# Unsplit keys and queries, half the weight pieces in part 1, and two sums that stay apart

## The chip, the cores and the metric

The kernel runs on one core of one Trainium2 chip. Its time is the device time of one execution in microseconds. The kernel before took 3178.27 us as the median of three runs (3177.66 to 3180.22).

## What is computed

One transformer layer on x of 8 sequences, 1024 tokens, 512 features, all in 32-bit numbers. The first half is latent attention with 16 heads (32 plain and 16 rotary features each), the second a gated feed forward whose weights and inputs are rounded block by block to a 4-bit grid:

```
x = x + attention(layernorm(x));  x = x + ffn(layernorm(x))
attention: c_q = x W_DQ; Qc = c_q W_UQ; Qr = rope(c_q W_QR)
           c_kv = x W_DKV; Kc = c_kv W_UK; V = c_kv W_UV; Kr = rope(x W_KR), one for all heads
           scores = clip([Qc,Qr].[Kc,Kr], -80, 80), causal; softmax(scores/sqrt(48)) V W_O
ffn: fp4(silu(fp4(x) fp4(w_gate)^T) * (fp4(x) fp4(w_up)^T)) fp4(w_down)^T
     fp4: per block of 16, scale = max|.|/6, nearest of 0,.5,1,1.5,2,3,4,6
```

## The kernel before

Precise products are made of rounded parts: a number is split into hi (rounded to the matrix engine's format) and lo (the rest), and hi.hi + hi.lo + lo.hi is summed. The kernel has three parts with a barrier between them, and every engine's program is written out by hand with counted semaphores.

Part 1 (`projections`) takes 16 half sequences of 512 tokens (`body(n, b, half, last)`). Each passes a list of units (`UNITS1`, L113) through a ring of four PSUM slots: C (both latents), KR (rotary keys), X0 and X1 (transposed, normalised x of the next half), K0, K1, Q0, Q1 (keys and queries), R0, R1 (rotary queries, once straight and once with neighbours exchanged), V0, V1. PE fills a slot, ACT rounds or copies it, DVE takes the rest. For keys and queries ACT writes hi and DVE lo (L442); for the rotary units DVE multiplies with cosine and sine (L424 to L429), POOL adds (L285), ACT rounds (L334), POOL subtracts (L288). DVE starts a body with the statistics of the next half's x (L348), which POOL turns into deviations (L266) and DVE into normalised x behind C (L362, tile sb_xhat). SP issues every DMA in order: next x (L209), rotary keys (L238), keys and queries, hi and lo (L244), rotary queries (L247), V (L250).

Part 2 (`attention`) takes 32 groups of four heads, each in twelve steps of 128 keys against up to 512 queries (`STEPS`, L520): four steps for the first half of the queries (512, 384, 256, 128 wide), eight for the second. In step k PE makes score(k+1), five rounds of products (L988), and then weigh(k-1): the probabilities with V (L1003) and with ones for the denominator (L1016). ACT takes the exponentials in two pairs of heads (L788), DVE clips (L839, L847). Score(k+1) needs the first pair of exp(k). Four of the steps (`SUMS`, L526) don't go through the ones matrix one by one: DVE adds their probabilities in two pairs (`add_up`, L857), adds the two sums once more (`add_sums`, L887), and PE sends the total through at the last step. Between its clips DVE also works off one piece of the feed forward's weights per group (nine operations on 528 columns, L911 to L960, with one product on ACT, L815) and the normalisation of both halves (`turn`, `invert`, `turn_back`, `normalise`, L864 to L879). SP stores the piece of the group before, loads the next group (k, q hi and lo, qr, kr, v) and a piece, and stores results.

Part 3 (`feed_forward`) is not touched. Its first weight rows are loaded at the end of part 2.

Of the kernel before, what the change touches and what calls it, by code (L numbers as in the profile page):

```python
# [18 lines left out]
F32 = mybir.dt.float32  # L19
# [25 lines left out]
def rope_tables():  # L45

    inv = np.power(np.float32(10000.0), -np.arange(0, DR, 2, dtype=np.float32) / np.float32(DR)).astype(np.float32)
    ang = np.arange(S, dtype=np.float32)[:, None] * inv
    cos, sin = np.cos(ang).T, np.sin(ang).T
    c = np.repeat(cos, 2, axis=0)  # L50
    s = np.repeat(sin, 2, axis=0)
    s[0::2] *= -1.0
    return np.ascontiguousarray(np.stack([np.tile(c, (P // DR, 1)), np.tile(s, (P // DR, 1))]).astype(np.float32))
# [59 lines left out]
UNITS1 = ["C", "KR", "X0", "X1", "K0", "K1", "Q0", "Q1", "R0", "R1", "V0", "V1"]  # L113
UNITS1_LAST = [u for u in UNITS1 if u[0] != "X"]
HI1 = ["C", "X0", "X1", "K0", "K1", "Q0", "Q1", "V0", "V1"]
# [3 lines left out]
def projections(nc, t, B):  # L119
    with ExitStack() as ctx:  # L120
# [8 lines left out]
        NW = O_QR + 512  # L129
# [3 lines left out]
        kr_raw = sb("kr_raw", [P, DC, DR])  # L133
        ident = sb("ident", [P, P])
# [11 lines left out]
        cos_sin = sb("cos_sin", [P, 2, S])  # L146
        turned = sb("turned", [P, 3, 2, BANK])

        kq_out = sb("kq_out", [P, 2, 2, 2, 4, BANK])
# [3 lines left out]
        w_raw = v_out.rearrange("p a b c -> p (a b c)")[:, 0:NW]  # L153

# [13 lines left out]
        ps_free = sem("p1_ps_free")  # L168
# [5 lines left out]
        stored = [sem(f"stored{h}") for h in range(2)]  # L174

        x_v = t["x"].rearrange("b (h u s p) d -> b h u p s d", h=2, u=2, p=P)
        kq_v = t["kq"].rearrange("k s (b m i) p t -> k s b (i p) m t", m=GROUPS, i=NI)
        rq_v = t["rq"].rearrange("s (b m i) r t -> s b (i r) m t", m=2, i=8)
# [6 lines left out]
        def units_of(last):  # L185
            return UNITS1_LAST if last else UNITS1

# [18 lines left out]
        def _(sp):  # L206
# [16 lines left out]
            sp.dma_start(w_raw[:, O_QR:O_QR + 256], t["W_QR"]).then_inc(s_w, 16)  # L223
            sp.dma_start(cos_sin[:], t["rope"].rearrange("k p t -> p k t")).then_inc(s_rope, 16)
            sp.wait_ge(xin_free, 2)
            load_x(0, 1)

            def body(n, b, half, last):
                units = units_of(last)
# [5 lines left out]
                sp.wait_ge(rope_lo, n * 3 + 3 + 1)  # L235
# [12 lines left out]
                sp.wait_ge(ps_free, unit(n, units.index("V1")) + RING1 + 1)  # L248
# [4 lines left out]
            blocks(sp, body)  # L253
            for h in range(2):
# [3 lines left out]
        def _(pool):  # L258
            pool.memset(mhalf[:], -0.5).then_inc(s_rstd, 1)
            pool.sem_inc(rope_lo, 3)  # L260
# [7 lines left out]
            inverse_deviation(0)  # L268

            def body(n, b, half, last):  # L270
                units = units_of(last)
                if not last:
                    inverse_deviation(n + 1)
                for k, name in enumerate(("KR", "R0", "R1")):
                    if name == "KR":
                        tu = turned[0:DR, k]
                        lo = kr_out[0:DR, half, 1, :]
                        hi = kr_out[0:DR, half, 0, :]
                    else:
                        tu = turned[:, k]  # L280
                        lo = r_out[:, half, 1, k - 1, :]
                        hi = r_out[:, half, 0, k - 1, :]

                    pool.wait_ge(ps_free, unit(n, units.index(name)) + RING1 + 1)
# [1401 lines left out]
```

## Time and profile before

| | |
|---|---|
| median of three runs | 3178.27 us |
| profiled execution, and its span | 3176.54 us, 3174.70 us |
| PE, DVE, ACT, POOL busy in the span | 95%, 84%, 39%, 21% |
| part 1 (first load of part 2) | to 391.66 us |
| part 2 (first score to first matmul of part 3) | 414.47 to 1399.78 us |
| granted TensorE clock, mean | 0.989 |

Times are counted from the start of the span. A matmul's duration in the profile reaches over the start of the next one; the spacing of starts tells what one costs. An idle time stands with the instruction that ended it and the one that released that.

### The profile page before, as it was taken

The page shows a single profiled execution, that of the slowest core. Times are in us where ns is not written, and L with a number is a line of the kernel's source. Part 1 is how long each engine was busy: PE and PEld are TensorE (multiplying, and loading weights), DVE is VectorE, ACT ScalarE, POOL GpSimd, SP SyncE. Part 2 cuts the span into 40 slices and gives each one's busy share as a digit, 9 for nine tenths or more (in the row PEclk, how much of TensorE's full clock was granted, in tenths as well). Part 3 has the DMA queues.
Part 4 walks back from the last instruction along what each step waited for, and adds up shares of the span by engine and source line. Part 5 has one row for each costly group of instructions (what it writes and reads, how often), then busy time and mean ns, then how long its engine had stood idle before and what let it go on. Part 6 is the DMA issues. An engine that isn't in the chain of part 4 may idle for free.

```text
span 3174.7 us, 65118 instructions
## 1 busy us (share of the span) xinstructions
PE 3028.5 (95%) x23276; PEld 2222.8 (70%) x23276; DVE 2666.9 (84%) x4496; ACT 1225.3 (39%) x1833; POOL 656.9 (21%) x632
## 2 busy tenths in 40 slices
PE   7999779999999999989999999999999999999999
PEld 6777634444444444447888888888888888888887
DVE  6777559999999999888888888888888888888886
ACT  3544346666666666652222222222222222222221
POOL 2434300000000000002223323332332232222332
PEclk9999889999999999989999999999999999999999
DMA  6999956665766666651000000000000000000000
GB/s 231 333 341 337 317 163 168 167 182 160 185 174 161 190 163 177 178 169 37 30 31 30 30 30 30 30 30 24 30 27 30 30 30 30 30 30 30 30 24 14
DMA packets 234571, 351.90 MB, mean 111 GB/s; under 512 B 17616, under 2 KB 117840, under 8 KB 234448
## 3 DMA queue, kind: packets, MB, share of 16 engines
q1 hardware_dynamic: 234448, 350.59, 36.3%
q8 instruction: 37, 0.61, 0.1%
q14 instruction: 86, 0.70, 0.1%
HBM read 205.55 MB, written 144.97 MB: 110 GB/s over the span
## 4 chain that ended last, share of the span: by engine, by line
PE 54%; DVE 1%; ACT 0%; issue 0%; POOL 0%; DVEq 0%
PE p_ring L1566 19%; PE p_ring L1594 15%; PE ps_od L1566 11%; PE ps_od L1546 5%; PE p_ring L1584 2%; PE p_ring L1574 1%; DVE sb_wg_lo L1462 0%; PE ps_od L1594 0%; PE p_ring L1546 0%; PE p_ring L1609 0%; DVE sb_fp_tmp L102 0%; DVE sb_wd_lo L1462 0%; DVE sb_h_amax L88 0%; DVE sb_stage L1433 0%; DVE sb_ht_lo L1451 0%
## 5 line engine op out<-in xcount | busy, mean ns | idle before, releaser
L788 ACT ACTIVATE sb_probs<-scores 128x1024 f32<-128x1024 f32 (+3 forms) x768 | 585.8, 812 | 348.9 <-PE scores L988 342.9
L847 DVE TENSOR_SCALAR sb_probs<-sb_probs 128x2048 f32<-128x2048 f32 (+3 forms) x320 | 289.1, 903 | 84.4 <-ACT sb_probs L788 81.3
L1003 PE MATMUL ps_od<-sb_probs,sb_v 128*32 128x512 f32 (+3 forms) x3072 | 328.2, 499 | 11.7 <-DVE sb_probs L847 7.2
L1264 POOL TENSOR_TENSOR sb_stage<-sb_stage,sb_h_inv 128x512 f32<-128x512 f32 (+1 forms) x192 | 210.3, 1095 | 544.4 <-DVE sb_h_inv L94 544.4
L988 PEld LDWEIGHTS scores<-sb_q_hi,sb_k_hi 32*128 32x128 f32 x1536 | 73.8, 182 | 338.7 <-ACT sb_probs L788 273.0
L1566 PE MATMUL p_ring<-sb_wg_hi,sb_xq_hi 128*128 128x512 f32 (+1 forms) x1024 | 295.3, 369 | 0.3 <-DVE sb_wd_lo L1462 0.3
L1566 PE MATMUL p_ring<-sb_wg_lo,sb_xq_hi 128*128 128x512 f32 (+1 forms) x1024 | 290.5, 365 | 0.0
L1566 PE MATMUL p_ring<-sb_wg_hi,sb_xq_lo 128*128 128x512 f32 (+1 forms) x1024 | 289.9, 364 | 0.0
L1594 PE MATMUL p_ring<-sb_wd_hi,sb_ht_hi 128*128 128x512 f32 x693 | 275.9, 398 | 0.0
L1594 PE MATMUL p_ring<-sb_wd_hi,sb_ht_lo 128*128 128x512 f32 x693 | 270.2, 390 | 0.0
L1594 PE MATMUL p_ring<-sb_wd_lo,sb_ht_hi 128*128 128x512 f32 x693 | 269.8, 389 | 0.0
L1270 POOL TENSOR_TENSOR sb_stage<-sb_stage,sb_h_scale 128x512 f32<-128x512 f32 (+1 forms) x192 | 189.7, 988 | 268.1 <-DVE sb_stage L104 268.1
L1330 ACT CAST sb_ht_hi<-p_ring 128x1024 fp32r<-128x1024 f32 (+1 forms) x127 | 94.1, 742 | 378.3 <-PE p_ring L1584 378.3
L988 PE MATMUL scores<-sb_q_hi,sb_k_hi 32*128 32x512 f32 (+3 forms) x1536 | 172.5, 439 | 64.0 <-DMA sb_v<-v 24.3
L839 DVE SCALAR_TENSOR_TENSOR sb_probs<-sb_probs,sb_bound 128x512 f32<-128x512 f32 x256 | 175.4, 685 | 47.8 <-ACT sb_probs L788 47.6
L102 DVE SCALAR_TENSOR_TENSOR sb_fp_tmp<-sb_stage 128x512 f32<-128x512 f32 (+1 forms) x192 | 206.0, 1073 | 6.6
L1247 POOL MEMSET sb_mhalf<- 128x1 f32 x1 | 0.1, 99 | 1007.3 <-POOLq L595 1007.3
L1566 PEld LDWEIGHTS p_ring<-sb_wg_hi,sb_xq_lo 128*128 128x128 f32 x1024 | 189.4, 188 | 21.2
L1566 PEld LDWEIGHTS p_ring<-sb_wg_lo,sb_xq_hi 128*128 128x128 f32 x1024 | 189.0, 188 | 21.1
L1566 PEld LDWEIGHTS p_ring<-sb_wg_hi,sb_xq_hi 128*128 128x128 f32 x1024 | 185.6, 189 | 20.9 <-issue 0.7
L1308 ACT ACTIVATE sb_stage<-sb_stage 128x512 f32<-128x512 f32 (+1 forms) x192 | 114.0, 594 | 208.7 <-POOL sb_stage L1264 208.7
L1016 PE MATMUL ps_od<-sb_probs,sb_ones 128*32 128x512 f32 (+3 forms) x2048 | 186.3, 435 | 4.5 <-DVE sb_added L887 3.9
(183 smaller groups left out, 6685.7 us busy)
## 6 DMA issues: line engine op xcount, KB each, us to landing
kq<-sb_kq_out SPq DMA_DIRECT2D x64, 1024.0 KB, 8.6
sb_xin<-in_L_attn_x_dram SPq DMA_DIRECT2D x32, 512.0 KB, 5.9
rq<-sb_r_out SPq DMA_DIRECT2D x32, 512.0 KB, 6.8
v<-sb_v_out SPq DMA_DIRECT2D x64, 256.0 KB, 6.0
sb_k_hi<-kq SPq DMA_DIRECT2D x32, 512.0 KB
sb_q_hi<-kq SPq DMA_DIRECT2D x32, 512.0 KB
sb_k_lo<-kq SPq DMA_DIRECT2D x32, 512.0 KB
sb_q_lo<-kq SPq DMA_DIRECT2D x32, 512.0 KB
```

The costliest lines, as they stand in the source:

```text
L102: dve.scalar_tensor_tensor(out=tmp, in0=big, scalar=1.5, in1=y, op0=ALU.max, op1=ALU.add).then_inc(sem, 1)
L788: act.activation(probs[:, k % PROBS, 2 * pair:2 * pair + 2, off:BANK], scores[(2 * k + pair) % RING2][:, :, off:BANK], ACT.Exp, scale=SCAL ...
L839: i = dve.scalar_tensor_tensor(out=pr, in0=pr, scalar=P_MIN, in1=bound[:].unsqueeze(1).to_broadcast([P, NI, P]), op0=ALU.max, op1=ALU.min)
L847: i = dve.tensor_scalar(pr, pr, P_MAX, P_MIN, ALU.min, ALU.max)
L988: mm = pe.matmul(scores[(2 * k + i // 2) % RING2][:, i % 2, off:BANK], key[s][rows, keys], query[s][rows, queries], start=(n == 0), stop=( ...
L1003: mm = pe.matmul(ps_o[rows, off:BANK], v_sb[s][:, j, rows], probs[:, k % PROBS, i, off:BANK], start=(j == 0), stop=last)
L1016: mm = pe.matmul(ps_d[DH * i:DH * i + DH, o:BANK], ones[:], src[:, i, o:BANK], start=start, stop=last and n == len(sources) - 1)
L1264: pool.tensor_tensor(x, x, spread(h_inv[:, a // QB:b // QB], (b - a) // QB), ALU.mult).then_inc(h_y, 1)
L1270: pool.tensor_tensor(x, x, spread(h_scale[:, a // QB:b // QB], (b - a) // QB), ALU.mult).then_inc(h_q, 1)
L1546: i = pe.matmul(ps[:, 0, :], at[a][:, g, :], wo[b][:, g, :], start=(g == 0 and a == b == 0), stop=(g == GROUPS - 1 and a == 1))
L1566: i = pe.matmul(ps[:, m, 0:b0 - a0], xt[a][:, c, :], wg[b][:, m, c, a0:b0], start=(c == 0 and a == b == 0), stop=(c == DC - 1 and a == 1))
L1594: i = pe.matmul(ps[:, 0, :], ht[a][:, c, :], wd[b][:, c, :], start=(c == 0 and a == b == 0), stop=(c == FC - 1 and a == 1))
```

## The change

Part 1. Keys and queries are stored once, unsplit (`kq` loses its hi/lo dimension); ACT copies them out and frees the slot, and DVE no longer takes their lo part. C becomes C0 (keys' latent) and C1 (queries'), a slot each. R0 and R1 become one unit R: its two halves hold the even and the odd rotary features, DVE multiplies each with two planes (cosine and a sine) in one operation of 1024 columns, and POOL and ACT work on 1024 columns too. The row statistics move from the head of the next body to behind R; POOL's deviation stands between R's addition and its subtraction. Half of the weight pieces (16 of 32) are worked off here, one in each half sequence, all by DVE, behind X1 (in the last behind KR); SP loads the next piece and stores this one between Q1 and the rotary queries.

Part 2. Raw keys and queries of a group are loaded a group ahead (`load_raw`); ACT rounds them behind exp(2) and exp(3) of the group before (`round_raw`), DVE subtracts at steps 3 and 9 (`rest_of_raw`), and PE's first score of a group waits for both. One piece is worked off in two groups. `add_sums` is gone: each sum goes through the ones matrix by itself, at steps 7 and 9. `turn` of the first half moves from step 3 to 4, `invert` and `turn_back` to 10, `normalise` to 11. SP no longer stores a piece ahead of every load.

```diff
-UNITS1 = ["C", "KR", "X0", "X1", "K0", "K1", "Q0", "Q1", "R0", "R1", "V0", "V1"]
+UNITS1 = ["C0", "C1", "KR", "X0", "X1", "K0", "K1", "Q0", "Q1", "R", "V0", "V1"]
...
                 for k, name in enumerate(("K1", "Q1")):
-                    sp.wait_ge(ps_free, unit(n, units.index(name)) + RING1 + 1)
-                    for s in range(2):
-                        sp.dma_start(kq_v[k, s, b, :, :, cols], kq_out[:, half, k, s]).then_inc(stored[half], 16)
-                sp.wait_ge(rope_lo, n * 3 + 3 + 3)
+                    freed(sp, n, name)
+                    sp.dma_start(kq_v[k, b, :, :, cols], kq_out[:, half, k]).then_inc(stored[half], 16)
+                if not last:
+                    sp.wait_ge(piece_ready, n + 1)
+                    sp.dma_start(piece_in[:], t["w_all"][n + 1]).then_inc(piece_loaded, 16)
+                sp.wait_ge(piece_done, n + 1)
+                sp.dma_start(t["wq_all"][n], piece_y[:]).then_inc(piece_stored, 16)
+                sp.wait_ge(rope_lo, n * 2 + 2 + 2)
                 for s in range(2):
-                    sp.dma_start(rq_v[s, b, :, :, cols], r_out[:, half, s]).then_inc(stored[half], 16)
+                    for c in range(2):
+                        sp.dma_start(rq_v[s, c, b, :, :, cols], r_out[:, half, s, c]).then_inc(stored[half], 16)
...
+                    (freed_last if last else freed)(pool, n, name)
+                    pool.tensor_tensor(a, a, b_, ALU.add).then_inc(rope_sum, 1)
+                    if name == "R" and not is_last(b):
+                        inverse_deviation(n + 2)
+                    pool.wait_ge(rope_hi, n * 2 + k + 1)
+                    pool.tensor_tensor(lo, a, hi, ALU.subtract).then_inc(rope_lo, 1)
...
+                    elif name == "R":
+                        pos = slice(half * BANK, (half + 1) * BANK)
+                        dve.wait_ge(ps_ready, number + 1)
+                        dve.wait_ge(rope_lo, n * 2 + 2)
+                        dve.tensor_tensor(turned[:, 0], ps[:, 0, :].unsqueeze(1).to_broadcast([P, 2, BANK]),
+                                          rope[:, 1:3, pos], ALU.mult)
+                        dve.tensor_tensor(turned[:, 1], ps[:, 1, :].unsqueeze(1).to_broadcast([P, 2, BANK]),
+                                          rope[:, 0:2, pos], ALU.mult).then_inc(dve_free, 1)
+                        if not is_last(b):
+                            row_stats(n + 2)
...
+                    if name == ("KR" if last else "X1"):
+                        dve.wait_ge(piece_loaded, n * 16 + 16)
+                        fp4_scales(dve, piece_in[:], piece_amax[:], piece_scale[:], piece_inv[:], piece_scaled,
+                                   n * SCALES_STEPS)
+                        dve.wait_ge(piece_stored, n * 16 + 16)
+                        dve.tensor_tensor(y, blocks_of(piece_in[:]), spread(piece_inv[:], WP // QB),
+                                          ALU.mult).then_inc(piece_ready, 1)
+                        dve.tensor_scalar(piece_big[:], piece_y[:], MAGIC, None, ALU.mult).then_inc(piece_magic, 1)
+                        fp4_round(dve, piece_y[:], piece_big[:], piece_tmp[:], piece_rounded, n * ROUND_STEPS)
+                        dve.tensor_tensor(y, y, spread(piece_scale[:], WP // QB), ALU.mult).then_inc(piece_done, 1)
...
+            def load_raw(it2, s):
+                g = it2 * 2 + s
+                sp.wait_ge(raw_split, g * 2 + 2)
+                for k in range(2):
+                    sp.dma_start(kq_raw[:, k], t["kq"][k, bass.ds(g * NI, NI)].rearrange("i p t -> (i p) t")
+                                 ).then_inc(raw_loaded, 16)
...
+            def round_raw(it2, s, k):
+                act.wait_ge(raw_loaded, it2 * 64 + (s * 32 + 32))
+                act.copy((k_hi, q_hi)[k][s][:], kq_raw[:, k]).then_inc(raw_rounded, 1)
...
+                    if k in (1, 2) and not last:
+                        round_raw(*following(it2, s), k - 1)
...
+            def rest_of_raw(it2, s, k):
+                dve.wait_ge(raw_rounded, it2 * 4 + (s * 2 + k + 1))
+                dve.tensor_tensor((k_lo, q_lo)[k][s][:], kq_raw[:, k], (k_hi, q_hi)[k][s][:].bitcast(F32),
+                                  ALU.subtract).then_inc(raw_split, 1)
...
                 if k == 0:
                     pe.wait_ge(loaded[s], it2 * LOADS2 + LOADS2)
+                    pe.wait_ge(raw_split, it2 * 4 + (s * 2 + 2 + 2))
...
+                for n, x in enumerate(SUMS):
+                    if k == x[1] + SUM_LAG:
+                        pe.wait_ge(summed, sums(it2, s, n + 1))
+                        sources.append((added[:, n], 0, n == 0))
-                if k == TOTAL_STEP:
-                    pe.wait_ge(total, totals(it2, s) + 2)
-                    sources.append((added[:, 0], 0, False))
```

## Rows read from the trace of the kernel before

**Rows 1.** Windows: length, busy PE, PEld, DVE, ACT, POOL, clock, DMA share, GB/s.

```profile
100.00:375.00 275.00, 268.93 (x1244) 216.62 (x1242) 208.19 (x334) 131.59 (x173) 107.40 (x86) 1.00 0.96 332
440.00:1380.00 940.00, 887.09 (x12628) 421.77 (x12620) 859.76 (x1270) 608.27 (x836) 0.00 (x0) 1.00 0.63 171
```

**Rows 2.** Waits of PE, part 1: total idle us, times, longest.

```profile
PE p_ring L458 <- DVE sb_xhat L362: 18.5, 16, 10.2
```

**Rows 3.** Timeline of PE, part 1: start, duration, instruction, [idle before].

```profile
198.25 0.40 PE L468 MATMUL p_ring<-sb_w_hi,sb_c_hi 128*128 128x512 f32 x1
...
201.05 0.40 PE L468 MATMUL p_ring<-sb_xt_hi,sb_w_hi 128*128 128x512 f32 x1
...
356.05 0.40 PE L468 MATMUL p_ring<-sb_xt_hi,sb_w_hi 128*128 128x512 f32 x1
```

**Rows 4.** Groups, part 1: count | busy us, mean ns | idle before.

```profile
L442 DVE TENSOR_TENSOR sb_kq_out<-p_ring,sb_kq_out 128x1024 f32<-128x1024 f32 x64 | 76.9, 1223 | 7.5 <-ACT sb_kq_out L324 4.1 <-DVE sb_xt_lo L373 3.2
...
L324 ACT CAST sb_kq_out<-p_ring 128x1024 fp32r<-128x1024 f32 x64 | 64.8, 1012 | 19.0 <-PE p_ring L468 19.0
L285 POOL TENSOR_TENSOR sb_turned<-sb_turned 128x512 f32<-128x512 f32 (+1 forms) x48 | 62.0, 1292 | 132.6 <-DVE sb_turned L425 77.2 <-DVE sb_turned L429 55.4
```

**Rows 5.** Window of one group, the piece's tile alone: columns as in rows 1.

```profile
917.40:947.71 30.31, 3.36 (x5) 0.65 (x1) 1.00 0.66 175
```

**Rows 6.** The page's costliest groups: DVE's rounding in part 3.

```profile
L102 DVE SCALAR_TENSOR_TENSOR sb_fp_tmp<-sb_stage 128x512 f32<-128x512 f32 (+1 forms) x192 | 206.0, 1073 | 6.6
```

**Rows 7.** Timeline of SP, part 1: issues of DMAs.

```profile
205.95 1.71 SPq L247 DMA_DIRECT2D rq<-sb_r_out  x2
207.90 5.29 SPq L250 DMA_DIRECT2D v<-sb_v_out  x4
213.82 2.03 SPq L209 DMA_DIRECT2D sb_xin<-in_L_attn_x_dram  x2
...
391.66 0.36 SPq L695 DMA_DIRECT2D sb_k_hi<-kq  x1
```

**Rows 8.** The page's DMA issues: count, KB each, median us to landing.

```profile
kq<-sb_kq_out SPq DMA_DIRECT2D x64, 1024.0 KB, 8.6
sb_xin<-in_L_attn_x_dram SPq DMA_DIRECT2D x32, 512.0 KB, 5.9
```

**Rows 9.** Timeline of PE at the start of part 2.

```profile
414.47 0.80 PE L988 MATMUL scores<-sb_q_hi,sb_k_hi 32*128 32x512 f32 x4 [19.79 <-DMA sb_v<-v]
```

**Rows 10.** Timeline of DVE at first and last group of part 2.

```profile
431.27 1.23 DVE L847 TENSOR_SCALAR sb_probs<-sb_probs 128x2048 f32<-128x2048 f32 x1 [3.11 <-ACT sb_probs L788]
...
1373.18 1.23 DVE L847 TENSOR_SCALAR sb_probs<-sb_probs 128x2048 f32<-128x2048 f32 x1 [1.31 <-ACT sb_probs L788]
```

**Rows 11.** Timeline of PE in one group of part 2.

```profile
919.05 0.50 PE L988 MATMUL scores<-sb_q_hi,sb_k_hi 32*128 32x512 f32 x4 [0.55 <-ACT sb_probs L788]
...
927.79 1.07 PE L1003 MATMUL ps_od<-sb_probs,sb_v 128*32 128x512 f32 x8
928.79 0.39 PE L988 MATMUL scores<-sb_q_hi,sb_k_hi 32*128 32x256 f32 x4
...
929.87 1.07 PE L1003 MATMUL ps_od<-sb_probs,sb_v 128*32 128x512 f32 x8 [0.22 <-DVE sb_probs L847]
930.75 1.04 PE L1016 MATMUL ps_od<-sb_probs,sb_ones 128*32 128x512 f32 x8
...
936.58 0.45 PE L988 MATMUL scores<-sb_q_hi,sb_k_hi 32*128 32x384 f32 x4
...
938.35 1.04 PE L1016 MATMUL ps_od<-sb_added,sb_ones 128*32 128x512 f32 x8
939.33 0.39 PE L988 MATMUL scores<-sb_q_hi,sb_k_hi 32*128 32x256 f32 x4
```

**Rows 12.** Waits of PE in part 2 for a load.

```profile
PE scores L988 <- DMA sb_v<-v: 4.5, 7, 1.1
```

**Rows 13.** Timeline of SP at the end of part 2.

```profile
1397.01 0.34 SPq L715 DMA_DIRECT2D wq_all<-sb_w_piece  x1
```

More of the change, by code:

```diff
@@ L186, in units_of, with freed, freed_last @@
             return UNITS1_LAST if last else UNITS1
+        def freed(eng, n, name):
+            if name in FREED_BY_ACT:
+                eng.wait_ge(act_free, (n + 1) * len(FREED_BY_ACT) + (FREED_BY_ACT.index(name) + 1))
+            else:
+                eng.wait_ge(dve_free, (n + 1) * len(FREED_BY_DVE) + (FREED_BY_DVE.index(name) + 1))
+        def freed_last(eng, n, name):
+            names = [u for u in FREED_BY_DVE if u[0] != "X"]
+            eng.wait_ge(dve_free, (n + 1) * len(FREED_BY_DVE) + (names.index(name) + 1))
         def slot(units, u):
@@ L403, in body @@
                 his = [u for u in HI1 if u in units]
-                if not last:
-                    row_stats(n + 1)
-                dve.wait_ge(stored[half], b * STORES1 + STORES1)
                 for name in units:
@@ L475, in body @@
                 units = units_of(last)
-                his = [u for u in HI1 if u in units]
-                for name in units:
-                    number = unit(n, units.index(name))
+                for place, name in enumerate(units):
+                    number = unit(n, place)
                     ps = ring[slot(units, name)]
+                    if place >= RING1:
+                        before = units[place - RING1]
+                        (freed_last if last and before in FREED_BY_DVE else freed)(pe, n, before)
+                    else:
+                        freed(pe, n - 1, UNITS1[place - RING1])
                     if name[0] == "X":
@@ L493, in body @@
                     elif name[0] in "KQ":
-                        if name == "K0":
-                            pe.wait_ge(ps_free, unit(n, units.index("C")) + RING1 + 1)
+                        if name in ("K0", "Q0"):
+                            (freed_last if last else freed)(pe, n, "C0" if name == "K0" else "C1")
                         off, c = (O_UK, ckv) if name[0] == "K" else (O_UQ, cq)
@@ L630, in attention @@
         w_inv = sb("w_inv", [P, WP // QB])
-        w_loaded = [sem(f"w_loaded{s}") for s in range(2)]
+        w_loaded = sem("w_loaded2")
         w_scaled = sem("w_scaled")
@@ L727, in body @@
                 if not first:
-                    before = (it2, 0) if s == 1 else (it2 - 1, 1)
-                    store_piece(*before)
                     if not last:
@@ L733, in body @@
                         load(*following(it2, s))
-                    store(*before, 1)
+                    store(*preceding(it2, s), 1)
+                if s == 0:
+                    if not (isinstance(it2, int) and it2 == G2 - 1):
+                        sp.wait_ge(w_y, it2 + 1)
+                        load_piece(it2 + 1)
+                else:
+                    store_piece(it2)
+                if not (isinstance(it2, int) and it2 == G2 - 1):
+                    load_raw(it2 + 1, s)
                 if last:
@@ L742, in body @@
                     ahead.load_tile(sp, 0, 1)
-                    for h in range(2):
-                        sp.wait_ge(w_stored[h], 16 * G2)
                     for n in range(PREP_SLOTS):
@@ L749, in _ @@
             groups(sp, body)
-            store_piece(G2 - 1, 1)
-            for h in range(2):
-                sp.wait_ge(w_stored[h], 16 * (G2 + 1))
+            sp.wait_ge(w_stored, 16 * (G2 + 1))
             for h in range(HALF):
@@ L943, in body @@
-                        dve.wait_ge(w_magic, piece + 1)
-                        dve.tensor_scalar(w_bits, w_bits, EXPONENT, TOP_MANTISSA, ALU.bitwise_and,
-                                          ALU.bitwise_or).then_inc(w_rounded, 1)
+                        add_up(it2, s, 1, 1)
                     elif k == 9:
-                        add_sums(it2, s, 0)
-                        own(dve, w_rounded, rounded + 1)
-                        dve.scalar_tensor_tensor(out=w_tmp[:], in0=w_big[:], scalar=1.5, in1=w_all, op0=ALU.max,
-                                                 op1=ALU.add).then_inc(w_rounded, 1)
+                        if not last:
+                            rest_of_raw(*following(it2, s), 1)
@@ L951, in body @@
                     elif k == 10:
[L952 to L955 removed]
+                        invert(it2, s, 0)
+                        turn_back(it2, s, 0)
                     elif k == 11:
+                        normalise(it2, s, 0)
@@ L1016, in weigh @@
                         mm = pe.matmul(ps_d[DH * i:DH * i + DH, o:BANK], ones[:], src[:, i, o:BANK], start=start,
-                                       stop=last and n == len(sources) - 1)
+                                       stop=last)
                 mm.then_inc(pv_done, 1)
```

309 lines of the change are left out of this document (159 added, 150 removed).

## The prediction

> **What bounds the kernel now.** I read the page's slices first (three parts: projections, attention, feed forward, of which the change touches the first two), then the windows of each part, then the waits of the engine that looks full, then its timeline. In part 1 PE is counted busy for 269 of 275 us, DVE for 208, and the DMA engines are 96% busy at 332 GB/s [rows 1]. PE sets the pace: the twelve matmuls of V take 201.05 - 198.25 = 2.80 us, 0.233 each, and the 84 of a half batch 19.6 us of a period of (356.05 - 201.05)/7 = 22.14 us [rows 3]. Its one repeated wait there is for sb_xhat: 18.5 us in 16 times, 10.2 of them once at the start, so 8.3/15 = 0.55 us in each half [rows 2]. Nothing on PE waits for DMA. In part 2 PE is counted busy 94%, DVE 91%, ACT 65% [rows 1], and one group takes (1373.18 - 431.27)/31 = 30.38 us [rows 10]. Which of the two full engines holds the other must be read from PE's steps, score(k+1) and then weigh(k-1). PE's idle time is only 52.9 us in 940, 1.7 us a group [rows 1]. In the step after a short weigh it waits 0.55 us for the exponential of its own last score, and once 0.22 us for a clip by DVE [rows 11]. So PE and the loop score, exponential, next score hold the group; DVE holds only small pieces of it.
>
> **Part 1: PE.** R0 and R1 become one R: 6 of 84 matmuls go, 6 x 0.233 = 1.40 us a half. The latents are made in two units, so what stands ahead of the normalisation is a rounding and a subtraction of 512 columns instead of 1024. These take 1.01 us on ACT and 1.22 on DVE now [rows 4]; half of that comes 1.1 us sooner, more than the wait of 0.55, which goes. The half batch falls to 22.14 - 1.95 = 20.19 us.
>
> **Part 1: what lies beside it.** DVE is busy 208.19/275 x 22.14 = 16.8 us of a half now. It loses four subtractions of keys and queries, 4 x 1.22 = 4.9 us [rows 4], and gains a weight piece: five operations on the piece's tile take 3.36 us in a group of part 2, 0.67 each [rows 5]; the other five (three on 33 numbers, the bit mask, the product with MAGIC, which was ACT's) lie between 0 and 0.67 each. I take 2.0 with the waits between dependent operations: 5.4 in all. DVE then has 17.3 of 20.2 us, and 18.6 at the upper bound: covered. The row statistics only change place. POOL takes 1.29 us for 512 columns [rows 4]; two such pairs become one pair of 1024, 2.58 each as I estimate, the same sum. ACT loses nothing and has the casts of the old R in one. DMA moves 332 GB/s x 22.14 us = 7.35 MB a half; 2.1 MB of the low parts go and 0.54 MB of the piece (in and out) come, so 5.8 MB in 20.2 us, 287 GB/s.
>
> SP's queue needs more care, because its order closes a ring: x lands, DVE takes the statistics behind R, POOL computes the deviation ahead of R's subtraction, SP stores R, then v, then loads x again. Now x is issued 213.82 - 205.95 = 7.9 us after the R store [rows 7]; R's store becomes four DMAs of half the size, which I price alike. The second x load is issued 1.0 later and lands after 5.9 [rows 7, 8]. Behind it stand two statistics and their gathering (about 1.9, priced as 512 columns like the subtractions), the deviation (at most 1.3, as any POOL operation here) and the subtraction, 2.6. Sum 20.6 against 20.2. The 5.9 was measured at a DMA share of 0.96; with fewer bytes I take it as short enough and the ring as not binding, and keep 0 to +6 us (15 x 0.4). The piece's two DMAs stand ahead of R's store, whose data comes later than the piece, so they cost SP nothing.
>
> In part 3, where POOL works beside it, the two-input rounding step of 512 columns takes DVE 1.07 us [rows 6], against 0.67 for the like in part 2 [rows 5], where POOL does nothing [rows 1]. Four such steps, 1.6 us a half, stay within DVE's 2.9 spare. By the Trainium skill ("SBUF — State Buffer", Who interferes with whom) a DVE operation with two SBUF inputs and a POOL operation that reads SBUF lock one another out for a whole instruction; the piece now lies beside POOL's subtraction of the rope keys. By that rule R and the normalisation behind it come up to 1.3 us later, some 0.3 beyond their cover, 15 x 0.3 = 4.5 us; the sum would be 3162 by the rule and 3158 by the row.
>
> Part 1 gains 15 x 1.95 = 29.3 us. Its last half and the way to the first load of part 2 take 391.66 - 356.05 = 35.6 us [rows 3, 7]: PE's six matmuls go (-1.4), but the piece now stands ahead of R on DVE and R's wide addition, cast and subtraction lie in a row behind it (+1.4, an estimate from the widths). I take 0, bounds -3 and +3.
>
> **First load.** From the first load to the first score 414.47 - 391.66 = 22.8 us pass, to the landing of v [rows 7, 9]. One group's keys and queries are 1.05 MB less; at 332 GB/s that is 3.2 us; I take -3. The two casts on ACT (1.0 each) and two subtractions on DVE (1.2 each) run while qr, kr and v still come; without that cover +2.2.
>
> **Part 2, the loop: slower.** Four matmuls with ones for one sum take 939.33 - 938.35 = 0.98 us [rows 11]. One set is needed now, behind weigh(11). After the change there are two, behind weigh(7) and weigh(9). Step by step: behind weigh(9) +0.98. Behind weigh(7) weigh alone takes 1.00 and weigh with ones behind it 0.88 (927.79 to 928.79, 929.87 to 930.75) [rows 11], so 0.88 + 0.98 - 1.00 = +0.86. The step that loses the set lasts 939.33 - 936.58 = 2.75 now; its score takes 1.09, and then the next score still waits for the exponential of 768 columns, 1.0 as after the same score at 927.79. So it falls only to 2.09, -0.66. Net +1.18 us of PE time a group. Against it stand waits that lose their cause: 0.22 for the clip at 929.87, since DVE has less to do ahead of it, and 4.5/31 = 0.15 for a late load [rows 12], since a group loads 2 MB less behind its start. That leaves +0.81; if all the rest of PE's idle time went too (1.7 - 0.55 - 0.22 - 0.15 = 0.78), +0.03. I take +0.45, between the two: 31 x 0.45 = +14 us, bounds 0 and 31 x 1.18 = 37.
>
> DVE in a group loses the two additions of sums (2.4) and half a piece (2.7), and gains two subtractions of 1.2 [rows 4]: 2.7 us less, and since DVE isn't what holds the group, this buys only the waits above. ACT gains two casts of 1.0 and loses half a product of 0.65 [rows 5]; it is idle 35% of a group, 10.6 us, and the casts stand behind exp(2) and exp(3), where PE has two weighs with ones to do. Without this cover they would cost 2 us a group. New waits: PE's first score of a group waits for the second subtraction, which stands on DVE where an addition of equal length stands now, two steps earlier; behind the score PE has weigh(10), so a late split would stop the whole group. Turning the first half's denominators moves past two clips, where PE needs that bank only at step 7; the normalisation and its store move to the group's end, where SP has only loads that wait for the same end.
>
> **End of part 2.** SP issues the last piece's store at 1397.01, its last DMA there [rows 13]. DVE's last steps lose two additions (2.4) and three operations of the piece (2.0), and gain the late normalisation; PE gains 1.8, and W_O's load now waits behind the piece's end. I take -2, bounds -4 and +1. Part 3 is untouched.
>
> **Sum.** -29.3 + 0 - 3 + 14 - 2 = -20.3. The profiled execution took 3176.54 us (3174.70 span and 1.84 around it), so 3156.2; the median of the three runs lies 1.7 above it: 3158.
>
> **Rivals.** (A) The sums cost nothing: DVE's 91% is the true bound of part 2, its 2.7 us less set PE's waits free, and the loop stays at 30.4: 3158 - 14 = 3144. For it speaks DVE's share, against it that PE's steps show few waits for DVE. (B) The ring of x or the pieces on DVE hold part 1 at 21.2 us a half instead of 20.2: 15 us back, 3173. For it speaks the ring's 20.6, against it the lighter DMA load. (C) Slower than before: the casts of raw keys and queries stand on ACT ahead of exp(3), their loads are issued only after the split of the group before, about 8 us earlier, and if they land later, ACT, PE and DVE stand still once a group. 512 KB land in 5.9 us, 1 MB stores in 8.6 [rows 8]. With 0.7 us of slack it decides from 8.7 us on, and eats the 20 us gain at 8.7 + 20/31 = 9.4; at 10 us it costs 31 x 1.3 = 40: 3198. Against it: nothing else is queued then. (D) DMA, not PE, paces part 1, and it keeps its 22.1: 3187. Against it: the bytes fall by a fifth.
>
> **How the numbers follow.** Forecast 0.55 (3148 to 3168), A 0.17, B 0.14, C 0.08, D 0.06. Less than 0.2% (6.4 us) can't be told from no change here. Faster by more: the forecast, A and over half of B's spread, 0.80; within it: the rest of B and half of D, 0.10; slower: C and half of D, 0.10. The range 3136 to 3176 takes in A and B.
>
> **What would show it.** Part 1: a half of 20.2 us, no wait for sb_xhat on PE, DMA under 0.9. Part 2: a group of 30.8 us, matmuls with sums 0.98 each twice a group, ACT's exp(3) not waiting for a raw load. If the group is under 30.4, A holds; if a half is over 21, B; a wait of ACT for a DMA names C.

## The result, and the profile after

The changed kernel takes 3169.62 us (median of 11, 3168.64 to 3172.80), the kernel before 3177.76 in the same runs: a ratio of 0.9975, 95% interval 0.9966 to 0.9984. The direction was forecast and the time lies in the stated range, but the gain is 8.1 us instead of about 20: the step that was to bring most of it, the shorter half of part 1, came only in part. Rival B, with the price of a half of 21.2 us, lies nearest.

The windows of the changed kernel, columns as in [rows 1]; the last one holds ten whole halves of part 1:

```profile
100.00:375.00 275.00, 247.71 (x1153) 199.22 (x1152) 232.17 (x391) 131.14 (x171) 106.46 (x65) 0.97 0.83 274
440.00:1380.00 940.00, 894.13 (x12684) 423.53 (x12676) 794.93 (x1112) 644.47 (x866) 0.00 (x0) 1.00 0.49 126
116.12:327.21 211.09, 201.90 (x940) 162.58 (x941) 193.03 (x331) 105.68 (x140) 83.60 (x50) 1.00 0.85 280
```

The first window makes part 1 look emptier than it is, as its last 18 us already lie behind part 1. Over the ten halves PE is busy 96% and DVE 91%, which is 193.03/10 = 19.3 us of a half. In part 2 PE is a little fuller and DVE 65 us emptier.

The wait that was to go, of PE for the normalised x in part 1 (total, times, longest; against [rows 2]):

```profile
PE p_ring L498 <- DVE sb_xhat L396: 23.4, 15, 10.6
```

The timeline of PE, two sets of transposes behind that wait, ten halves apart (against [rows 3]):

```profile
116.12 2.00 PE L498 MATMUL p_ring<-sb_ident,sb_xhat 128*128 128x128 f32 x16 [0.90 <-DVE sb_xhat L396]
...
327.21 1.98 PE L498 MATMUL p_ring<-sb_ident,sb_xhat 128*128 128x128 f32 x16 [1.00 <-DVE sb_xhat L396]
```

One wait of 10.6 us at the start is as before; the other 14 are (23.4 - 10.6)/14 = 0.91 us each, where 0.55 was. A half takes (327.21 - 116.12)/10 = 21.11 us: 1.03 less than before, not 1.95.

The milestones. The timeline of SP, its first load of part 2 (against [rows 7]):

```profile
374.43 0.84 SPq L741 DMA_DIRECT2D sb_kq_raw<-kq  x2
```

The timeline of PE, its first score (against [rows 9]):

```profile
395.64 0.80 PE L1063 MATMUL scores<-sb_q_hi,sb_k_hi 32*128 32x512 f32 x4 [18.90 <-DMA sb_v<-v]
```

The timeline of DVE, the same clip of the first and the last group (against [rows 10]):

```profile
413.06 1.23 DVE L908 TENSOR_SCALAR sb_probs<-sb_probs 128x2048 f32<-128x2048 f32 x1 [3.09 <-ACT sb_probs L845]
...
1367.76 1.23 DVE L908 TENSOR_SCALAR sb_probs<-sb_probs 128x2048 f32<-128x2048 f32 x1 [1.15 <-ACT sb_probs L845]
```

| stretch of the profiled execution | before | after | change | forecast |
|---|---|---|---|---|
| part 1, to the first load | 391.66 | 374.43 | -17.2 | -29.3 |
| first load to first score | 22.81 | 21.21 | -1.6 | -3 |
| first score to the clip in group 1 | 16.80 | 17.42 | +0.6 | 0 |
| 31 groups of part 2 | 941.91 | 954.70 | +12.8 | +14 |
| from there to part 3's first matmul | 26.60 | 25.79 | -0.8 | -2 |
| part 3 | 1774.92 | 1777.05 | +2.1 | 0 |
| span | 3174.70 | 3170.6 | -4.1 | -20.3 |

Part 3's code is the same. In the profiled executions of the kernels below it lasts from 1773.3 to 1778.4 us, so its +2.1 is scatter. The profile is also that of the slowest of the eleven runs (3172.80), so the median's gain of 8.1 is the better figure. Of the 12 us that are missing, part 1 alone misses 12.

### The profile page after: what moved, and what is told of

It reads as the page before. It is cut to its first block, busy times and chain, and to the rows that moved or that the text cites. A ratio compares the mean times of both kernels' runs of the same rounds, so it can differ in the third digit from the quotient of the medians.

```text
span 3170.6 us, 65004 instructions
## 1 busy us (share of the span) xinstructions
PE 3027.9 (95%) x23436; PEld 2215.5 (70%) x23436; DVE 2652.8 (84%) x4432; ACT 1272.6 (40%) x1881; POOL 652.1 (21%) x600
## 4 chain that ended last, share of the span: by engine, by line
PE 55%; DVE 1%; ACT 0%; issue 0%; POOL 0%; DVEq 0%
PE p_ring L1642 19%; PE p_ring L1670 15%; PE ps_od L1642 11%; PE ps_od L1622 5%; PE p_ring L1660 2%; PE p_ring L1650 1%; PE ps_od L1670 0%; PE p_ring L1622 0%; DVE sb_wg_lo L1538 0%; PE p_ring L1685 0%; DVE sb_fp_tmp L102 0%; DVE sb_wd_lo L1538 0%; DVE sb_h_amax L88 0%; DVE sb_stage L1509 0%; PE ps_od L1685 0%
## 5 line engine op out<-in xcount | busy, mean ns | idle before, releaser
L1642 PEld LDWEIGHTS p_ring<-sb_wg_lo,sb_xq_hi 128*128 128x128 f32 x1024 | 189.1, 188 | 21.1
```

Source lines behind the costliest of these rows:

```text
L1642: i = pe.matmul(ps[:, m, 0:b0 - a0], xt[a][:, c, :], wg[b][:, m, c, a0:b0], start=(c == 0 and a == b == 0), stop=(c == DC - 1 and a == 1))
```

## Experiments

Two questions: what holds a half at 21.1 us, and is it really PE that the loop of part 2 pays with? All times are medians of 4 to 11 runs; the ratio is to the kernel before on the same chip.

| kernel | time, us | ratio, 95% interval | a half, us | a group, us |
|---|---|---|---|---|
| changed kernel | 3169.62 | 0.9975 [0.9966, 0.9984] | 21.13 | 30.80 |
| e1_keys_cast_early | 3161.52 | 0.9949 [0.9935, 0.9962] | 20.57 | |
| e2_rope_cast_late | 3179.15 | 1.0001 [0.9992, 1.0010] | 21.79 | |
| e3_no_piece_part1 | 3151.05 | 0.9915 [0.9901, 0.9928] | 19.91 | |
| e4_sums_joined | 3172.49 | 0.9983 [0.9974, 0.9992] | 21.08 | 30.81 |
| e5_joined_splits_early | 3133.86 | 0.9853 [0.9837, 0.9868] | 21.07 | 29.55 |
| e6_pool_apart | 3150.07 | 0.9908 [0.9893, 0.9923] | 19.91 | |
| e7_before_sums_apart | 3205.64 | 1.0092 [1.0077, 1.0106] | | 31.22 |
| e8_both | 3113.16 | 0.9793 [0.9779, 0.9806] | 19.91 | 29.54 |
| e9_stores_reordered | 3165.89 | 0.9966 [0.9954, 0.9978] | 21.09 | |
| e10_pool_keys_apart | 3150.67 | 0.9920 [0.9907, 0.9934] | 20.04 | |
| e11_splits_early_apart | 3169.90 | 0.9979 [0.9970, 0.9988] | 21.08 | 30.78 |

A half is the mean distance of SP's loads of x over nine or ten halves (22.14 before), a group the distance of the clips as in the table above, over 31.

### Part 1: what holds the half

First where DVE's time went. Its groups in part 1 of the changed kernel (count | busy us, mean ns | idle before):

```profile
L396 DVE TENSOR_SCALAR sb_xhat<-sb_xin,sb_moments,sb_rstd 128x512 f32<-128x512 f32 x44 | 32.4, 794 | 0.0
...
L477 DVE TENSOR_TENSOR sb_piece_y<-sb_piece_in,sb_piece_inv 128x528 f32<-128x528 f32 x12 | 20.0, 1667 | 0.4
...
L102 DVE SCALAR_TENSOR_TENSOR sb_piece_tmp<-sb_piece_big,sb_piece_y 128x528 f32<-128x528 f32 x12 | 8.5, 709 | 0.4
```

The three work on like shapes, yet the piece's first product takes 1.67 us and the rounding step 0.71. The timelines over one half show who is beside it. POOL's two subtractions in the changed kernel:

```profile
281.73 2.40 POOL L320 TENSOR_TENSOR sb_r_out<-sb_turned,sb_r_out 128x1024 f32<-128x1024 f32 x1
...
291.36 1.29 POOL L320 TENSOR_TENSOR sb_kr_out<-sb_turned_kr,sb_kr_out 16x512 f32<-16x512 f32 x1 [2.92 <-ACT sb_kr_out L364]
```

DVE in the same stretch:

```profile
281.63 1.29 DVE L443 TENSOR_TENSOR sb_c_lo<-p_ring,sb_c_hi 128x512 fp32r<-128x512 f32 x2 [0.96 <-ACT sb_c_hi L351]
282.84 2.94 DVE L396 TENSOR_SCALAR sb_xhat<-sb_xin,sb_moments,sb_rstd 128x512 f32<-128x512 f32 x4
...
290.62 0.18 DVE L90 TENSOR_SCALAR sb_piece_scale<-sb_piece_amax 128x33 f32<-128x33 f32 x1
...
291.46 1.76 DVE L477 TENSOR_TENSOR sb_piece_y<-sb_piece_in,sb_piece_inv 128x528 f32<-128x528 f32 x1
```

DVE comes to the piece's product at 291.46, 0.10 us after POOL took up its subtraction of the rotary keys, which ends at 292.65; the product ends at 293.22, 0.57 behind that. The four normalising operations begin at 282.84 in the middle of POOL's subtraction of 2.40 us (until 284.13) and take 2.94 us together, 0.79 on average over all halves. One of the four carries the whole loss. The first takes 1.57 us and ends 0.28 behind POOL's end, the three others take 0.53 each:

```profile
282.84 1.57 DVE L396 TENSOR_SCALAR sb_xhat<-sb_xin,sb_moments,sb_rstd 128x512 f32<-128x512 f32 x1
```

The subtraction of C at 281.63, with one input in PSUM, takes its usual 0.69 a piece beside the same POOL operation.

**e1_keys_cast_early** moves POOL's subtraction of the rotary keys off the product:

```diff
-                    if name == "K1":
+                    if name == "K0":
                         act.wait_ge(rope_sum, n * 2 + 1)
                         act.copy(kr_out[0:DR, half, 0, :].bitcast(F32R), turned_kr[:, 0, :]).then_inc(rope_hi, 1)
```

> The changed kernel with one edit in part 1: ACT rounds the rotary keys behind K0 instead of behind K1, so that POOL's subtraction of 1.29 us falls beside the piece's one-input operations and not beside its first product, which took 1.76 us instead of 0.67 there. Theory (in the changed kernel the half batch of 21.1 us is a ring: piece on DVE, products of R on DVE, addition of 1024 columns on POOL, cast of R on ACT ahead of the casts of C, normalisation on DVE, transposes on PE): the product falls to about 0.7, PE's wait of 0.9 us for sb_xhat all but goes, the half falls to 20.2 to 20.4, and the time by 12 to 14 us against the changed kernel, to about 3156 to 3158 us. Rival 1 (the ring is that of x through SP's queue): half 21.1, time 3169. Rival 2 (the two engines overlapping is chance and the product is slow by itself): the product stays at 1.7, half 21.1, 3169.

Measured: 3161.52, a half of 20.57; PE's wait fell from 0.9 to 0.4. DVE's groups, columns as above:

```profile
L396 DVE TENSOR_SCALAR sb_xhat<-sb_xin,sb_moments,sb_rstd 128x512 f32<-128x512 f32 x44 | 30.2, 745 | 0.0
...
L477 DVE TENSOR_TENSOR sb_piece_y<-sb_piece_in,sb_piece_inv 128x528 f32<-128x528 f32 x12 | 8.5, 708 | 0.4
...
L90 DVE TENSOR_SCALAR sb_piece_scale<-sb_piece_amax 128x33 f32<-128x33 f32 x12 | 8.3, 691 | 0.4
```

The product is at 0.71, which Rival 2 excluded. But POOL now lies on a scaling of 33 numbers, which takes 0.69 us where it took 0.18, and the normalisation still has 0.75. So the theory's direction held and its size did not: half of the loss only moved.

**e2_rope_cast_late** takes the cast of R on ACT out of the way of C's casts:

```diff
...
+                    if name == "C1":
+                        act.wait_ge(rope_sum, n * 2 + 1)
+                        act.copy(r_out[:, 1 - half, 0].bitcast(F32R), turned[:, 0]).then_inc(rope_hi, 1)
-                    if name == "V1":
-                        act.wait_ge(rope_sum, n * 2 + 2)
+                    if last and name == "V1":
+                        act.wait_ge(rope_sum, n * 2 + 3)
                         act.copy(r_out[:, half, 0].bitcast(F32R), turned[:, 0]).then_inc(rope_hi, 1)
...
```

> The changed kernel with one edit in part 1: ACT takes the cast of R behind both casts of the next half's C instead of ahead of them, so the normalisation no longer waits for POOL's addition of 2.40 us; POOL's subtraction and SP's store of R come about 1.5 us later. Theory (ring through POOL's addition and ACT's order): the casts of C follow PE's C0 and C1 directly, PE's wait for sb_xhat falls from 0.9 to 0.0 to 0.3, half 20.3 to 20.5, time 3157 to 3161 us. Rival 1 (ring of x through SP's queue): the later store of R delays the next x, half 21.1 to 22, time 3169 to 3182. Rival 2 (DVE alone is full, the order on ACT doesn't matter): half 21.1, 3169.

Measured: 3179.15, slower by 10 us than the changed kernel. The time of the theory of ACT's order did not come. DVE's wait for the cast of C did fall, from 1.0 us a half to 0.4, but the normalisation behind it lost more. So the time is in Rival 1's range for another reason. The normalisation in the timeline of DVE:

```profile
290.47 3.96 DVE L400 TENSOR_SCALAR sb_xhat<-sb_xin,sb_moments,sb_rstd 128x512 f32<-128x512 f32 x4
```

POOL's subtraction in its timeline:

```profile
290.85 2.38 POOL L321 TENSOR_TENSOR sb_r_out<-sb_turned,sb_r_out 128x1024 f32<-128x1024 f32 x1 [1.11 <-ACT sb_r_out L368]
```

The transposes in that of PE:

```profile
293.57 2.00 PE L503 MATMUL p_ring<-sb_ident,sb_xhat 128*128 128x128 f32 x16 [1.56 <-DVE sb_xhat L400]
```

POOL's operation came with the cast to 290.85, and now begins just behind the first of the four normalising operations. These take 3.96 us together (the second alone 2.59, the others 0.53 each), and PE gets the first two of them only at 293.57, behind POOL's end at 293.23.

**e3_no_piece_part1** leaves out DVE's ten operations on the piece, the product with MAGIC among them, and puts one copy in their place, so the pieces stay unrounded:

```diff
-                        fp4_scales(dve, piece_in[:], piece_amax[:], piece_scale[:], piece_inv[:], piece_scaled,
-                                   n * SCALES_STEPS)
...
+                        dve.tensor_copy(piece_y[:], piece_in[:]).then_inc(piece_ready, 1)
                         own(dve, piece_ready, n + 1)
...
+                        dve.sem_inc(piece_done, 1)
```

> The changed kernel with the nine operations of the weight piece in part 1 replaced by one copy of 528 columns (the 16 pieces are loaded and stored, but not rounded). Theory (the piece on DVE closes the ring): half 20.2, no wait of PE for sb_xhat, time 3155 to 3157 us. Rival 1 (ring of x, or PE itself at 21.1): half 21.1, time 3168 to 3169.

Measured: 3151.05, a half of 19.91, no wait of PE for the normalised x. So PE alone would run at 19.9, and neither x nor the stores hold it. The time is 4 us better than expected, as the theory had counted the piece alone: DVE's groups show the normalisation at 0.54 again, too:

```profile
L396 DVE TENSOR_SCALAR sb_xhat<-sb_xin,sb_moments,sb_rstd 128x512 f32<-128x512 f32 x44 | 21.0, 540 | 0.0
```

**e6_pool_apart** keeps the piece and moves only POOL, with SP's order to suit:

```diff
...
                     pool.wait_ge(rope_hi, n * 2 + k + 1)
+                    if name == "KR" and not last:
+                        pool.wait_ge(piece_done, n + 1)
+                    if name == "R" and not is_last(b):
+                        pool.wait_ge(xin_free, (n + 2) * 2 + 2)
                     pool.tensor_tensor(lo, a, hi, ALU.subtract).then_inc(rope_lo, 1)
```

> The changed kernel, in part 1 only: POOL's two subtractions are moved to stretches in which DVE reads PSUM (rotary keys' behind the piece, rotary queries' behind the normalisation), and SP stores v and loads the next x ahead of the rotary queries so that the later subtraction delays no load. Theory (the half of 21.1 is stretched by POOL and DVE locking one another out: the piece's product 1.67 instead of 0.71, four normalising operations 0.79 instead of 0.54 each, 2.0 us a half on the ring): both go to 0.71 and 0.54, PE's wait for sb_xhat goes, half 19.9 to 20.1, time 3150 to 3154 us. Rival (POOL's 2.4 us operations are the ring themselves, or the piece's own length is): half 20.5 or more, 3160 or more.

**e9_stores_reordered** has SP's new order without the four added lines, **e10_pool_keys_apart** with the first two of them.

> Half of e6 as its control: SP's order of e6 (v and the next x ahead of the rotary queries, rotary keys behind the piece), but POOL's subtractions where the change has them. Theory (POOL and DVE locking one another out): no change to the changed kernel, half 21.0 to 21.2, 3167 to 3171 us. Rival (it was SP's order that gave e6 its gain): half 19.9, 3150.

> The other half in part: SP's order of e6 and POOL's subtraction of the rotary keys behind the piece; that of the rotary queries stays beside the normalisation. Theory: the piece's product falls from 1.67 to 0.71, the normalising operations stay near 0.75 to 0.8; the half falls by 0.7 to 1.0, to 20.1 to 20.4, time 3153 to 3158 us. Rival (the normalisation is the link that counts): half 20.9 or more, 3166 or more.

Measured: e6 3150.07 with a half of 19.91, e9 3165.89 with 21.09, e10 3150.67 with 20.04. The normalisation and the product in DVE's groups of e9:

```profile
L402 DVE TENSOR_SCALAR sb_xhat<-sb_xin,sb_moments,sb_rstd 128x512 f32<-128x512 f32 x44 | 32.4, 794 | 0.0
...
L483 DVE TENSOR_TENSOR sb_piece_y<-sb_piece_in,sb_piece_inv 128x528 f32<-128x528 f32 x12 | 20.0, 1669 | 0.4
```

of e10:

```profile
L404 DVE TENSOR_SCALAR sb_xhat<-sb_xin,sb_moments,sb_rstd 128x512 f32<-128x512 f32 x44 | 24.8, 622 | 0.0
...
L485 DVE TENSOR_TENSOR sb_piece_y<-sb_piece_in,sb_piece_inv 128x528 f32<-128x528 f32 x12 | 8.5, 708 | 0.4
```

and of e6:

```profile
L406 DVE TENSOR_SCALAR sb_xhat<-sb_xin,sb_moments,sb_rstd 128x512 f32<-128x512 f32 x44 | 21.0, 540 | 0.0
...
L487 DVE TENSOR_TENSOR sb_piece_y<-sb_piece_in,sb_piece_inv 128x528 f32<-128x528 f32 x12 | 8.5, 709 | 0.4
```

With the piece on DVE and POOL out of its way, part 1 runs at PE's pace as if there were no piece (e3 and e6 are alike to 1 us). SP's order alone leaves the half where it was; e9's time lies 1.1 us under its range. The keys' subtraction put apart gives 21.09 - 20.04 = 1.05 us of the half, that of the queries the last 0.13. These are not the prices of the two collisions by themselves: in e10 the normalisation, expected at 0.75 to 0.8, fell to 0.62 although its subtraction was not moved, and the time came 2.3 us under its range. That the two collisions together cost the half its 1.2 us is settled by e6 and e9.

### Part 2: what the group pays with

**e7_before_sums_apart** does the one part alone, in the kernel before: `add_sums` goes, and PE takes each sum at its step as in the diff of the change.

> The kernel before with one part of the change alone: the two sums go through the ones matrix apart, at steps 7 and 9, and the two additions of sums are gone. Theory of the prediction's sum (PE holds the loop; 0.86 + 0.98 - 0.66 us more of PE a group, waits for clips of 0.2 to 0.4 gone): group 31.1 to 31.4, time 3200 to 3209 us. Rival A (DVE is the bound, its 2.4 us less pay for the matmuls): group 30.2 to 30.5, 3172 to 3181.

Measured: 3205.64, 26.9 us more than before, with runs from 3200.7 to 3214.7, of which the profile shows the fastest. The mean of 31.22 us is in the theory's range by chance: by the distances of first scores the usual group takes 30.72 (their median; 30.31 before, 30.76 in the changed kernel), and three of the 31 take 34.7 to 36.9, eight groups apart. What stopped these three the profile doesn't name, and this stays open. The usual group is 0.4 longer than before: between the two texts. So of the net 1.18 us that PE has to do more, taking DVE's two additions away (2.4 us) pays about 0.8, and both stand half refuted. And the whole of the change's loss in the loop, 0.41 us a group, is there with the sums alone.

**e4_sums_joined** puts the two additions back into the changed kernel, at DVE's steps 9 and 10, and one set of matmuls at the last step:

```diff
                     elif k == 9:
                         if not last:
                             rest_of_raw(*following(it2, s), 1)
+                        add_sums(it2, s, 0)
                     elif k == 10:
+                        add_sums(it2, s, 1)
...
-                for n, x in enumerate(SUMS):
-                    if k == x[1] + SUM_LAG:
-                        pe.wait_ge(summed, sums(it2, s, n + 1))
-                        sources.append((added[:, n], 0, n == 0))
...
+                if k == TOTAL_STEP:
+                    pe.wait_ge(total, it2 * 4 + (s * 2 + 2))
+                    sources.append((added[:, 0], 0, False))
```

> The changed kernel with the two sums of part 2 added once more by DVE (two additions of 1024 columns, at steps 9 and 10) and one set of matmuls with ones at the last step, as in the kernel before; all else as changed. Theory (PE and the loop of score and exponential hold the group, DVE has room): a group falls from 30.80 by 0.8 to 1.2 us, to 29.6 to 30.0, time 3169.6 - 25 to 37 = 3133 to 3145 us. Rival (DVE's lighter load is what keeps the group at 30.8; its 2.4 us more bring PE's waits for clips back): group 30.4 to 30.8, time 3157 to 3170.

Measured: 3172.49, no gain; the theory missed by 27 us and more. The window of 870 us, columns as in [rows 1]:

```profile
440.00:1310.00 870.00, 803.73 (x11532) 388.20 (x11532) 799.41 (x1087) 601.82 (x806) 0.00 (x0) 1.00 0.50 128
```

PE's waits there:

```profile
PE scores L1072 <- DVE sb_q_lo L947: 32.9, 27, 1.2
PE scores L1072 <- ACT sb_probs L847: 16.6, 34, 0.6
```

PE is 92% busy now and waits 32.9 us in 27 groups, 1.2 each, for a wait that the changed kernel doesn't have: the low part of the next queries. DVE is also at 92%. Either DVE as a whole is the bound, or only this one subtraction comes late, behind the four steps in which each clip has an addition behind it.

**e5_joined_splits_early** tells these apart: the same, with the subtractions at steps 2 and 3.

```diff
                     elif k == 2:
...
+                        if not last:
+                            rest_of_raw(*following(it2, s), 0)
                     elif k == 3:
                         if not last:
-                            rest_of_raw(*following(it2, s), 0)
+                            rest_of_raw(*following(it2, s), 1)
...
                     elif k == 9:
-                        if not last:
-                            rest_of_raw(*following(it2, s), 1)
                         add_sums(it2, s, 0)
```

> The changed kernel with the sums joined as in e4_sums_joined and both subtractions of raw keys and queries one to six steps earlier on DVE (keys at step 2, queries at step 3), where DVE still idles 1.65 and 0.58 us. In e4 PE saved its matmuls, but waited 1.2 us a group for sb_q_lo, since DVE came to that subtraction late; the group stayed at 30.8. Theory (DVE was late at that one place, and PE holds the group otherwise): the wait goes, a group takes 29.5 to 29.8, time 3169.6 - 31 to 40 = 3130 to 3139 us. Rival (DVE as a whole is the bound once it adds the sums: 28.3 us busy a group, in the steps of width 512 full): PE waits for clips instead, group 30.4 to 30.8, 3157 to 3170.

Measured: 3133.86, a group of 29.55. The same window:

```profile
440.00:1310.00 870.00, 835.60 (x12012) 402.44 (x12004) 832.28 (x1132) 627.79 (x839) 0.00 (x0) 1.00 0.54 134
```

and PE's waits:

```profile
PE scores L1072 <- ACT sb_probs L847: 17.9, 39, 0.6
```

DVE is at 96%, and no matmul of PE waits for it; the one wait listed is for the exponential. A DVE that full does not hold this loop once its order is right.

In the kernel before, the same window reads:

```profile
440.00:1310.00 870.00, 822.11 (x11708) 390.73 (x11704) 798.03 (x1179) 561.77 (x774) 0.00 (x0) 1.00 0.63 171
```

There DVE has 798.03/870 x 30.38 = 27.9 us of work in a group, in e5 832.28/870 x 29.55 = 28.3. With the sums joined as before and DVE a little busier, a group is 0.83 us shorter. So it was not DVE's load that held the group in the kernel before. Which of the moves freed it, the subtractions' place, the halved pieces or the earlier loads, was not tested one by one.

**e11_splits_early_apart** is the control, the earlier subtractions without the joined sums.

> The changed kernel with only the earlier subtractions of e5 (keys at step 2, queries at step 3), the sums apart as in the change. Theory (PE's matmuls hold the group, the sums apart are what the group pays): group 30.7 to 30.8 as in the changed kernel, 3166 to 3171 us. Rival (the earlier subtractions, not the joined sums, gave e5 its gain): group 29.5 to 30, 3134 to 3147.

Measured: 3169.90, a group of 30.78. The earlier subtractions alone give nothing; the 1.23 us between its group and e5's are the sums.

**e8_both** is e5 and e6 together.

> e5 and e6 together. Both theories: the two gains add, 3169.6 - 17 - 35 = 3112 to 3122 us. If only that of part 1 holds: 3150 to 3154; if only that of part 2: 3130 to 3139.

Measured: 3113.16, 65.6 us under the kernel before and some 56 under the changed one. The gains add.

## Why the prediction was wrong

**Part 1, the half batch: the step that failed.** "Half of that comes 1.1 us sooner, more than the wait of 0.55, which goes." The wait grew to 0.91. The six matmuls did go (PE alone runs at 19.91 in e3 and e6, against 20.19 forecast), but the wait's price depended on DVE reaching C in time, and DVE was costed as a sum of busy time, 17.3 of 20.2 us. With POOL out of its way that sum is right. Ten halves of e6:

```profile
115.90:315.20 199.30, 199.30 (x942) 163.53 (x941) 173.02 (x332) 106.66 (x141) 83.28 (x51) 1.00 0.88 295
```

DVE is busy 17.3 us of a half there. In the changed kernel it is busy 19.3, and was late: what counts is the path from one normalisation through transposes, low parts, piece, rotary products and statistics to the next, at the lengths that the operations have beside POOL. On this path nearly everything DVE does stands in a row. Two lengths on it were wrong. The piece's product was priced at 0.67 from part 2, where POOL does nothing, and took 1.67; the normalisation was priced as before, 0.54, and took 0.79. That is 1.0 + 4 x 0.25 = 2.0 us a half, more than the 0.9 that PE waited.

The row of part 3 had shown the sign, and more of it than was read. Its 1.07 us [rows 6] is a mean of two shapes. In the kernel before, DVE's groups of part 3 by shape are:

```profile
L102 DVE SCALAR_TENSOR_TENSOR sb_fp_tmp<-sb_stage 128x512 f32<-128x512 f32 x112 | 148.4, 1325 | 3.8
...
L102 DVE SCALAR_TENSOR_TENSOR sb_fp_tmp<-sb_stage 128x384 f32<-128x384 f32 x55 | 30.7, 559 | 1.9
```

So the step of 512 columns takes 1.33 beside POOL, twice the 0.67 of part 2 [rows 5] and not 0.4 more. The prediction gave the product's delay "DVE's 2.9 spare" as cover, and let the row outvote the rule. By the Trainium skill ("SBUF — State Buffer", Who interferes with whom) two SBUF inputs contend with a POOL operation that reads SBUF, and so can `tensor_scalar`, while `tensor_reduce` never does, and the one that starts second stands still until the other ends. For DVE the traces agree: the product takes 1.67 against 0.71, a normalising operation 1.57 against 0.53 and, where POOL had just begun, 2.59 (e2), the scaling of 33 numbers 0.69 against 0.18 (e1). Each of these ends 0.05 to 0.6 us behind POOL's end. C's subtraction stayed at 0.69 beside POOL, and a reduction of 384 columns that lies wholly inside a POOL operation of part 3 took 0.55 (1996.04 to 1996.59 in 1995.61 to 1996.68, kernel before), where one of 512 takes 0.69. That POOL stands still where DVE started first no run shows: in e2 it begins 0.16 us before a normalising operation ends and takes its usual 2.38. The prediction applied only the half of the rule on two inputs, and so missed the normalisation, which stands on the path itself. Its 4.5 us for the rule should have been 15 x (21.11 - 20.19) = 13.8.

**Part 1, x and the stores.** The ring of 20.6 us through SP's queue was not what held (e9: 21.09 with the stores and x moved). Rival B had the right price from the piece, and the wrong one from x.

**Part 1, the way out.** Forecast 0, bounds 3 either way; 17.2 less 15 x 1.03 leaves -1.8. Within.

**First load.** -3 forecast, -1.6 measured, a small miss in size.

**Part 2, the loop: right in the price of the sums, in part by luck in the net.** +14 forecast, +12.8 measured; 30.83 forecast for a group, 30.80 measured. In the timeline of PE, of one group:

```profile
1101.72 1.04 PE L1092 MATMUL ps_od<-sb_added,sb_ones 128*32 128x512 f32 x8
1102.69 0.39 PE L1063 MATMUL scores<-sb_q_hi,sb_k_hi 32*128 32x256 f32 x4
...
1106.72 1.04 PE L1092 MATMUL ps_od<-sb_added,sb_ones 128*32 128x512 f32 x8
1107.58 0.83 PE L1092 MATMUL ps_od<-sb_probs,sb_ones 128*32 128x384 f32 x8
```

The matmuls of a sum cost 1102.69 - 1101.72 = 0.97 and 1107.58 - 1106.72 = 0.86, twice a group as forecast (0.98 each). Taking them back out is worth 1.23 us a group (e11 against e5, 30.78 - 29.55), against the net 1.18 of the sum. As the change costs only 0.42 us a group, waits worth 0.8 went with it, where the prediction could name 0.37 and took half of the rest; that the half was near is luck. The profile shows them in part: PE's idle time fell from 1.7 to 1.5 us a group, the rest of the 0.8 stands in no wait by name. By e7 it is enough for them to go that DVE's two additions go, so rival A was two thirds right in what it expected. But its ground was wrong, as DVE's load was not the bound (e5). The other lesson is e4's: DVE's order can hold PE at one place while its share looks harmless.

**Rivals C and D.** Raw loads did not come late, and the one wait of ACT for them is 0.3 us; DMA is at 0.85 over the ten halves of part 1, and at 0.88 in e6, where the half is shorter. PE's and ACT's waits in part 2:

```profile
PE scores L1063 <- ACT sb_probs L845: 28.9, 72, 0.6
...
ACT sb_k_hi L825 <- DMA sb_kq_raw<-kq: 0.3, 1, 0.3
```

PE waits for the exponential alone, 0.9 us a group; the waits for clips and for v of [rows 11, 12] are gone, as forecast. Part of them may only have changed their name: the wait for the exponential was 18.4 us in 42 times in the same window before.

## What to carry over

A piece of work that looks covered by idle time must be laid on the path between the two waits it stands between, at the durations it has beside its new neighbours; a forecast of 17.3 busy us in 20.2 hid a path that was full. And a mean over several shapes must be taken apart before it is used as a price. Where POOL and DVE share a stretch, put POOL's operations beside those of DVE that kept their time here, with an input in PSUM or a reduction: two waits, with SP's order to suit, gave 19 us here. And before an engine's work is given to another because it looks full, look for the one operation that is late: two additions that brought DVE to 96% made no matmul wait once the subtraction that PE waited for stood ahead of the crowded steps.

## What the runs showed that was not expected

- A DVE operation of 33 numbers stands still beside POOL like one of 528 columns: 0.69 us for 0.18 (e1).
- Making POOL's operation later made the kernel slower (e2, +10 us): which DVE operation it falls on is worth more than whether it waits.
- DVE at 96% of a window of 870 us held up no matmul (e5).
- The same collision stands in part 3, 1.33 us for 0.67 (above), and no run touched it; whether it costs time there is open.
